# One step in four of a two-layer GRU makes all three gates' sums in one PSUM bank

### Which function is being tuned?

```python
def step(h, xt):                      # xt = x @ Wih.T + bih
    hg = h @ Whh.T + bhh
    xr, xz, xn = jnp.split(xt, 3, axis=-1)
    hr, hz, hn = jnp.split(hg, 3, axis=-1)
    r = jax.nn.sigmoid(xr + hr)
    z = jax.nn.sigmoid(xz + hz)
    n = jnp.tanh(xn + r * hn)
    h_new = (1.0 - z) * n + z * h
    return (h_new, h_new)
```

### What was edited?

Steps with j % 4 != 1 keep r first and in its own bank. The others (j = 1, 5, 9, 13, and by the distance of 20 slots in both layers in the same slots) make n, z and r at once with 16 matmuls of 192 columns into one bank, and r is turned from there. As both banks now need r's biases and projection, the zn pieces of the projection grow from 128 to 192 columns and the r piece stays. On VectorE, layer 0's turning of r comes after the other layer's state scan in these steps.

```diff
+def r_first(j):
+    return j % 4 != 1
...
-        nz_sums = [[banks[2 + l][:, p * 3 * U:(p + 1) * 3 * U] for p in range(2)] for l in range(2)]
+        sums = [[banks[2 + l][:, p * NGATE * U:(p + 1) * NGATE * U] for p in range(2)] for l in range(2)]
...
-        def project_zn(pe, l, p, kt):
+        def project_all(pe, l, p, kt):
             for g in range(NQ):
-                mm = pe.matmul(nz_sums[l][p][32 * g:32 * g + 32, U:], stage[l][:, kt, :], w_x[l][:, kt, g, 0:2 * U],
+                mm = pe.matmul(sums[l][p][32 * g:32 * g + 32, U:], stage[l][:, kt, :], w_x[l][:, kt, g, :],
...
-            for kt in range(KT):
-                for g in range(NQ):
-                    mm = pe.matmul(r_sums[l][p][32 * g:32 * g + B * (j + 1)], state_tile(l, j, kt), w_h[l][:, kt, g, 2 * U:],
-                                   start=False, stop=False, tile_position=(0, 32 * g), skip_group_check=True)
-            mm.then_inc(s["r"], 1)
+            if r_first(j):
+                for kt in range(KT):
+                    for g in range(NQ):
+                        mm = pe.matmul(r_sums[l][p][32 * g:32 * g + B * (j + 1)], state_tile(l, j, kt), w_h[l][:, kt, g, 2 * U:],
+                                       start=False, stop=False, tile_position=(0, 32 * g), skip_group_check=True)
+                mm.then_inc(s["r"], 1)
...
+            width = 2 * U if r_first(j) else 3 * U
             for kt in range(KT):
                 for g in range(NQ):
-                    mm = pe.matmul(nz_sums[l][p][32 * g:32 * g + B * (j + 1), 0:2 * U], state_tile(l, j, kt),
-                                   w_h[l][:, kt, g, 0:2 * U],
+                    mm = pe.matmul(sums[l][p][32 * g:32 * g + B * (j + 1), 0:width], state_tile(l, j, kt), w_h[l][:, kt, g, 0:width],
...
         def dve_turn_r(v, l, t):
-            v.wait_ge(s["r"], j + 1)
+            if r_first(j):
+                v.wait_ge(s["r"], sum(r_first(i) for i in range(j + 1)))
+                at = r_sums[l][p]
+            else:
+                v.wait_ge(s["pe"], j + 1)
+                at = sums[l][p][:, 2 * U:3 * U]
...
-                if t0 is not None:
+                if t0 is not None and r_first(j):
                     dve_turn_r(v, 0, t0)
                 if 0 <= s - 1 - LAG < T:
                     dve_h(v, 1, s - 1 - LAG)
+                if t0 is not None and not r_first(j):
+                    dve_turn_r(v, 0, t0)
...
-                act.activation(nz_sums[l][1 - p], biases[l][:, 0:3 * U], ACT.Identity).then_inc(s["bias"], 1)
+                act.activation(sums[l][1 - p], biases[l][:], ACT.Identity).then_inc(s["bias"], 1)
```

More of the change, by code:

```diff
@@ L292, in place_biases @@
                     strip = slice(32 * g, 32 * g + 32)
-                    pe.matmul(nz_sums[l][p][strip], ones[:, :], w_b[l][:, g, 0:3 * U], start=p == 0, stop=False,
+                    pe.matmul(sums[l][p][strip], ones[:, :], w_b[l][:, g, :], start=p == 0, stop=False,
                               tile_position=(0, 32 * g), skip_group_check=True)
-                    mm = pe.matmul(r_sums[l][p][strip], ones[:, :], w_b[l][:, g, 3 * U:], start=p == 0, stop=False,
+                    mm = pe.matmul(r_sums[l][p][strip], ones[:, :], w_b[l][:, g, 2 * U:3 * U], start=p == 0, stop=False,
                                    tile_position=(0, 32 * g), skip_group_check=True)
@@ L301, in project_r @@
                 for g in range(NQ):
-                    pe.matmul(r_sums[l][p][32 * g:32 * g + 32], stage[l][:, kt, :], w_x[l][:, kt, g, 2 * U:],
+                    pe.matmul(r_sums[l][p][32 * g:32 * g + 32], stage[l][:, kt, :], w_x[l][:, kt, g, U:2 * U],
                               start=False, stop=False, tile_position=(0, 32 * g), skip_group_check=True)
-        def project_zn(pe, l, p, kt):
+        def project_all(pe, l, p, kt):
             for g in range(NQ):
-                mm = pe.matmul(nz_sums[l][p][32 * g:32 * g + 32, U:], stage[l][:, kt, :], w_x[l][:, kt, g, 0:2 * U],
+                mm = pe.matmul(sums[l][p][32 * g:32 * g + 32, U:], stage[l][:, kt, :], w_x[l][:, kt, g, :],
                                start=False, stop=False, tile_position=(0, 32 * g), skip_group_check=True)
@@ L353, in project_at @@
                     pe.wait_ge(sets[l][p]["turn"], 2 * (t % CH) + 2)
-                mm = project_zn(pe, l, 1 - p, kt)
+                mm = project_all(pe, l, 1 - p, kt)
                 if kt == KT - 1:
@@ L380, in turn_xn @@
             v.transpose(n_second[l][p][:, :, :, 2].rearrange("p i b -> p b i"),
-                        blocks(nz_sums[l][p][:, 2 * U:])).then_inc(sets[l][1 - p]["xn"], 1)
+                        blocks(sums[l][p][:, 3 * U:])).then_inc(sets[l][1 - p]["xn"], 1)
         def dve_turn_r(v, l, t):
@@ L386, in dve_turn_r @@
             s = sets[l][p]
-            v.wait_ge(s["r"], j + 1)
+            if r_first(j):
[4 more added lines that the diff above has]
+                at = sums[l][p][:, 2 * U:3 * U]
             if j == CH - 1 and t < T - 1:
                 v.wait_ge(s["go"], 1)
-            v.transpose(r_pre[l][:].rearrange("p i b -> p b i"), blocks(r_sums[l][p])).then_inc(s["turn"], 1)
+            v.transpose(r_pre[l][:].rearrange("p i b -> p b i"), blocks(at)).then_inc(s["turn"], 1)
         def dve_turn_nz(v, l, t):
@@ L398, in dve_turn_nz @@
                 v.wait_ge(sets[l][1 - p]["xn"], 1)
-            v.transpose(n_first[l][:, :, :, 2].rearrange("p i b -> p b i"), blocks(nz_sums[l][p][:, 0:U])).then_inc(s["for_n"], 1)
-            v.transpose(z_pre[l][:].rearrange("p i b -> p b i"), blocks(nz_sums[l][p][:, U:2 * U])).then_inc(s["turn"], 1)
+            v.transpose(n_first[l][:, :, :, 2].rearrange("p i b -> p b i"), blocks(sums[l][p][:, 0:U])).then_inc(s["for_n"], 1)
+            v.transpose(z_pre[l][:].rearrange("p i b -> p b i"), blocks(sums[l][p][:, U:2 * U])).then_inc(s["turn"], 1)
         def dve_n(v, l, t):
@@ L457, in act_r @@
             if j == 1 and places_biases(t):
-                act.activation(r_sums[l][1 - p], biases[l][:, 3 * U:], ACT.Identity).then_inc(s["bias"], 1)
+                act.activation(r_sums[l][1 - p], biases[l][:, 2 * U:3 * U], ACT.Identity).then_inc(s["bias"], 1)
         def act_zn(act, l, t):
@@ L792, in _ @@
                 sp.dma_start(w_b[l][0:1, :, U:NGATE * U], a[f"b_x{l}"]).then_inc(s_bld, 16)
-                sp.dma_start(w_b[l][1:2, :, 0:2 * U], a[f"b_h{l}"][:, :, 0:2 * U]).then_inc(s_bld, 16)
-                sp.dma_start(w_b[l][1:2, :, 3 * U:], a[f"b_h{l}"][:, :, 2 * U:]).then_inc(s_bld, 16)
+                sp.dma_start(w_b[l][1:2, :, 0:3 * U], a[f"b_h{l}"]).then_inc(s_bld, 16)
             for nb in range(1, NTB):
@@ L817, in _ @@
                         mix_input(pe, i, q, kt)
-            pe.wait_ge(s_bld, 16 * 6)
+            pe.wait_ge(s_bld, 16 * 4)
             pe.wait_ge(s_gate, KT + 1)
@@ L826, in _ @@
             for kt in range(KT):
-                mm = project_zn(pe, 0, 0, kt)
+                mm = project_all(pe, 0, 0, kt)
             mm.then_inc(s_x0, 1)
@@ L861, in _ @@
                 v.wait_ge(s_bps, l + 1)
-                v.tensor_copy(biases[l][:, 0:3 * U], nz_sums[l][0])
-                v.tensor_copy(biases[l][:, 3 * U:], r_sums[l][0]).then_inc(s_bsb, 1)
+                v.tensor_copy(biases[l][:], sums[l][0]).then_inc(s_bsb, 1)
             v.wait_ge(s_x0, 1)
@@ L932 @@
         rows = _state_rows if l else _rows
-        arrays[f"w_x{l}"] = rows(_gate_columns(i[f"L0_cond_Wih{l}"], (Z, N, R)))
+        arrays[f"w_x{l}"] = rows(_gate_columns(i[f"L0_cond_Wih{l}"], (Z, R, N)))
         arrays[f"w_h{l}"] = _state_rows(_gate_columns(i[f"L0_cond_Whh{l}"], (N, Z, R)))
-        arrays[f"b_x{l}"] = _gate_columns(i[f"L0_cond_bih{l}"], (Z, N, R))[None]
+        arrays[f"b_x{l}"] = _gate_columns(i[f"L0_cond_bih{l}"], (Z, R, N))[None]
         arrays[f"b_h{l}"] = _gate_columns(i[f"L0_cond_bhh{l}"], (N, Z, R))[None]
```

### Where does the old version spend its time?

How to read it: one execution, slowest core, us unless ns; L and a number is a source line. 1 busy time by engine, 2 the same in 40 slices (tenths; PEclk the granted TensorE clock), 3 DMA queues, 4 the chain that set the end, 5 groups by cost and what they waited for, 6 DMA issues and landing times.

```text
span 2297.9 us, 173684 instructions
## 1 busy us (share of the span) xinstructions
PE 2130.3 (93%) x75884; PEld 1595.9 (69%) x75884; DVE 1838.0 (80%) x11072; ACT 1174.0 (51%) x6589; POOL 541.4 (24%) x2410
## 2 busy tenths in 40 slices
PE   6988999999999999999999999999999999999977
PEld 4666667677776776776777777777777676776754
DVE  4888888887888888887888888888888887888863
ACT  2555555555555555555555555555555554555531
POOL 1222222222222222222222222222222222222210
PEclk9999999999999999999999999999999999999999
DMA  5000000000000000000000000000000000000000
GB/s 208 5 5 5 5 5 5 24 5 5 10 5 24 5 5 10 5 23 5 5 10 23 5 5 10 5 24 5 5 9 5 23 5 5 9 5 23 5 4 30
DMA packets 7820, 33.51 MB, mean 15 GB/s; under 512 B 1344, under 2 KB 3472, under 8 KB 5776
## 3 DMA queue, kind: packets, MB, share of 16 engines
q1 hardware_dynamic: 7056, 22.38, 2.6%
HBM read 20.22 MB, written 2.16 MB: 10 GB/s over the span
## 4 chain that ended last, share of the span: by engine, by line
PE 67%; DVE 18%; ACT 9%; issue 5%; DMA 0%; SPq 0%; POOL 0%; DVEq 0%; POOLq 0%
PE bank L332 30%; PE bank L323 22%; PE bank L267 13%; DVE n_first L399 7%; DVE cells L419 5%; ACT factors L464 5%; ACT cells L468 3%; DVE z_pre L400 2%; DVE r_pre L390 2%; PE bank L307 1%; PE bank L302 1%; ACT act_t L674 1%; DVE bank L408 1%; DVE x L636 0%; PE bank L622 0%
## 5 line engine op out<-in xcount | busy, mean ns | idle before, releaser
L332 PE MATMUL bank<-w_h,cells 128*14 128x128 f32 (+4 forms) x32768 | 1363.5, 274 | 31.3 <-issue 28.8
L323 PE MATMUL bank<-w_h,cells 128*14 128x64 f32 (+4 forms) x32768 | 947.1, 225 | 113.2 <-DVE cells L419 77.8
L323 PEld LDWEIGHTS bank<-w_h,cells 128*14 128x14 f32 (+4 forms) x32768 | 641.8, 113 | 571.4 <-DVE cells L419 514.0
L332 PEld LDWEIGHTS bank<-w_h,cells 128*14 128x14 f32 (+4 forms) x32768 | 885.3, 111 | 66.8 <-issue 61.7
L506 POOL TENSOR_SCALAR cells<-cells 128x4 f32<-128x4 f32 x2048 | 463.5, 226 | 1683.0 <-DVE cells L419 1680.8
L464 ACT ACTIVATE factors<-z_pre 128x4 f32<-128x4 f32 x2048 | 428.0, 209 | 514.3 <-DVE z_pre L400 460.6
L399 DVE STREAM_TRANSPOSE n_first<-bank 128x64 f32<-128x64 f32 x2048 | 607.7, 297 | 99.1 <-PE bank L332 85.2
L456 ACT ACTIVATE n_second<-r_pre 128x4 f32<-128x4 f32 x2048 | 426.3, 208 | 509.9 <-DVE r_pre L390 494.1
L419 DVE TENSOR_TENSOR_SCAN cells<-factors,cells 128x18 f32<-128x18 f32 x2048 | 396.3, 193 | 263.9 <-ACT cells L468 182.4
L390 DVE STREAM_TRANSPOSE r_pre<-bank 128x64 f32<-128x64 f32 x2048 | 480.5, 235 | 45.9 <-PE bank L323 43.1
L400 DVE STREAM_TRANSPOSE z_pre<-bank 128x64 f32<-128x64 f32 x2048 | 427.8, 209 | 0.0
(11 more groups left out here) (90 smaller groups left out, 621.1 us busy)
## 6 DMA issues: line engine op xcount, KB each, us to landing
c_all<-weights SPq DMA_DIRECT2D x8, 1024.0 KB
x_t<-in_x_t SPq DMA_DIRECT2D x4, 512.0 KB, 5.9
w_1e<-in_w_1e SPq DMA_DIRECT2D x1, 2048.0 KB
w_2e<-in_w_2e SPq DMA_DIRECT2D x1, 2048.0 KB
out_y<-y SPq DMA_DIRECT2D x8, 256.0 KB, 2.6
w_x<-in_w_x SPq DMA_DIRECT2D x2, 768.0 KB, 7.8
w_h<-in_w_h SPq DMA_DIRECT2D x2, 768.0 KB, 9.7
w<-in_w SPq DMA_DIRECT2D x3, 512.0 KB
```

The costliest lines, as they stand in the source:

```text
L323: mm = pe.matmul(r_sums[l][p][32 * g:32 * g + B * (j + 1)], state_tile(l, j, kt), w_h[l][:, kt, g, 2 * U:], start=False, stop=False, tile_ ...
L332: mm = pe.matmul(nz_sums[l][p][32 * g:32 * g + B * (j + 1), 0:2 * U], state_tile(l, j, kt), w_h[l][:, kt, g, 0:2 * U], start=False, stop=F ...
```

### What were the times without the change?

| | before |
|---|---|
| time, median of 3 | 2301.77 us (2290.92 to 2302.7) |
| profiled execution: time, span | 2299.69 us, 2297.9 us |
| PE busy | 2130.3 us (93%), 75884 matmuls |
| DVE busy | 1838.0 us (80%) |
| ACT busy | 1174.0 us (51%) |
| granted TensorE clock | 0.996 |
| starts of layer 0's r matmuls in six neighbouring slots | 1013.22, 1015.23, 1017.29, 1019.73, 1021.84, 1024.03 us |
| PE idle ahead of r's matmuls (L323) | 113.2 us, 77.8 of it released by the state scan (L419) |
| PE idle ahead of n and z's matmuls (L332) | 31.3 us, 28.8 of it "issue" |

### What happened to the run time?

New time over old: 0.9717, so faster.

| | before | after |
|---|---|---|
| time, median of 10 runs | 2302.24 us (2290.92 to 2309.29) | 2236.21 us (2232.63 to 2240.92) |
| span of the profiled execution | 2297.9 us | 2236.8 us |
| matmuls; packets of the larger instruction queue | 75884; 594 | 67692; 530 |

The ratio is 0.9717, 95% interval 0.9699 to 0.9734. A slower kernel, 2319 us, had been forecast. The granted TensorE clock was 0.996 in the profiled execution before and 0.994 after, so the clock has no part in it.

A forecast was written before the change was run, and what follows sets the result against it. Each layer's own cycle and TensorE's queue were taken to bound the recurrence nearly evenly, with issue stalls on top. Later r +25 us, wider projection +13 and fewer packets -20 summed to +18: 2319 us, between 2285 and 2348.

The forecast's parts named there:

- the price of the stalls: TensorE's instruction fetch: stalls go with packets at some 0.35 us each, so about 64 fewer packets give -20 us.
- the way to the other side: TensorE's instruction fetch, barely in time: fewer instructions end most stalls, half of 180 us gone, 2250 us; chance of faster 0.24.
- r last in the merged steps: Merged steps' chain: r's transpose and tanh delay n's scan, about 0.15 us a cycle; +25 us after offsets.
- Merging gives TensorE next to nothing: Recurrence matmuls on TensorE: time goes with columns, so merging saves at most 0.05 us where many rows are loaded.
- The wider projection pieces, +13 us: Projection before layer 0's step on a full TensorE: 0.1 us each at 2 of 16 slots, +13 us; layer 1's have slack.

### Why was the prediction wrong?

**The main cause.** The kernel became 2.8% faster (2302.24 to 2236.21 us) because TensorE hardly ever runs out of instructions any more. Its instructions come in blocks of 16 KB, 256 instructions each, nearly all of them loads and matmuls. Each block comes as one packet of the larger instruction queue. Before, 176 stalls of over 0.3 us stood inside groups of weight loads that wait for nothing, between 200 and 2000 us, 101.5 us in all; after, 13 with 7.5 us. They stand at block ends: numbered among TensorE's instructions, all of them fall on the same place of 256. With tiny matmuls added to the changed kernel behind layer 1's step, so that the packets went from 530 back to 592, the time was 1.0096 of the kernel before and 112 stalls were back; with one wide matmul in each of the same places, and 541 packets, it was 0.9808 with 12 stalls.

**The step that failed: the price of the stalls.** The prediction took their whole cost (0.15 to 0.2 us a slot), divided it by the packets (0.35 us each) and took 64 packets off: -20 us. It treated the stalls as proportional to the instructions. They are not: 11% fewer instructions took away 93% of the large stalls (176 to 13). In time, let the usual slots of a chunk of 16 be the sum of the median distances between layer 0's state scans, and the long slots what the means add to it. The long slots fell from 2.02 to 0.47 us a chunk, which is 81 us in the 52 chunks from slot 176 to 1007, where -20 us had been forecast for the whole run. The cost of all stalls had been put too high, if anything (2.02 / 16 is 0.13 us a slot); it is the share that would go that was wrong.

A stall is what is left when TensorE uses up a block faster than the next one arrives. The distances between packets show how near the kernel was to that: hardly any is below 3.3 us in the kernels before and after and in the four variants (1st percentile 3.30 to 3.33), and before, 27% of them were under 3.5 us, after 9%. Before, a chunk had 2365 instructions of TensorE in 32.40 us of usual slots, so 256 lasted 3.5 us; after, it has 2109 in 32.67 us, so 256 last 4.0 us. The time that a block lasts grew by an eighth, from the edge to clear of it: 80% of the blocks were taken up within 1.6 us of their packet's end before, 16% after. Of 483 packets between 200 and 2000 us 176 had a large stall before: most cost nothing, and a mean price hid that.

The prediction did name this as the way to the other side ("fewer of them end most stalls; half of 180 us gone would give 2250 us"), and gave 0.24 to a faster kernel. What decides between the two stood in the trace of the kernel before, in the distances of the packets and the fixed time from a packet's end to a stall's end.

The Trainium skill, "Runtime: NRT & Kernel Launch", section "Instruction fetch mechanics", says that instructions are refilled in 16 KiB blocks of 256, and that fetching is hidden, since dispatch is slower than the refill. The packets of 16,384 bytes agree. That it is hidden does not hold here: a block went in 3.5 us, and the stalls of 101.5 us ended about 1.4 us after a packet's end.

**r last in the merged steps: right.** The prediction said that n's scan would start 0.5 us after the first transpose instead of 0.33, for a cycle longer by 0.12 to 0.15 us. It was 0.52 us in the step read (1027.68 to 1028.20), and the medians of the four merged slots rose by 0.18, 0.17, 0.10 and 0.22 us, somewhat more than forecast. But part of that is given back by the slot behind slot 9: slot 10 went from 2.21 to 1.98. (Slot 12 went from 2.10 to 1.98 too, but with the wider projection alone it was 1.99 already.) Over the chunk the usual slots are 0.27 us longer, about 17 us in all, where +25 and +13 had been forecast for merging and projection together. At equal instructions, the changed kernel with the tiny matmuls added (1.0096) lies 1.1% above the kernel that has the wider projection pieces but no merged step (0.9984), 23 to 26 us by the medians and by the ratios, of which the added matmuls' own TensorE time is a part: it is a ceiling on what merging costs.

**Merging gives TensorE next to nothing: right.** 16 matmuls of 192 columns took 0.84 us from first start to last end (median), 0.03 us less than the two blocks together (0.87).

**The wider projection pieces, +13 us: wrong.** The prediction had them delay layer 0's step by 0.1 us in two slots of 16. With them alone the kernel took 0.9984 (0.9963 to 1.0004) of the time before. The piece stands before layer 0's step on a full TensorE as said, but slots 9 and 12 became shorter by 0.07 and 0.11 us where slots 11 and 13 became longer by 0.13 and 0.05: a delay in one slot is taken back in the next, whose slack of about 0.2 us had been counted only for layer 1. How it is taken back is argued from the medians and was not tested.

### What carries over to other kernels?

Count the instructions of a stretch as well as its columns. Here TensorE stalled in the middle of groups that wait for nothing when 256 instructions lasted 3.5 to 3.6 us (112 to 176 stalls in the kernel before, in the one with the wider projection pieces alone and in the one with tiny matmuls added), and hardly when they lasted 3.9 to 4.0 us (12 to 29 stalls in the changed kernel, in the one with wide matmuls added, and in the kernel before with the mixture's matmuls on the whole array). No run lies between. Such a cost is nearer to a threshold than to a rate, so it must not be spread over the packets: look at how many of the fetches stall, and by how much the time between them exceeds the shortest seen (3.3 us). A merge that lengthens a layer's cycle by 0.15 us may be worth it when it buys that distance. Whether fewer merged steps than one in four would have done was not tested.

### What did the runs show of the hardware that was not expected?

Stalls for instructions end at a fixed time behind the packet: 1.39 to 1.45 us (medians) after its end in the kernels before and after and in the four variants, 5% to 95% within 1.23 and 1.59 us, while the packets themselves took about 1.0 us. What happens in these 1.4 us no view shows. Between 200 and 2000 us no block in any of them was taken up sooner than 1.1 us after its packet's end.

TensorE's blocks of 256 can be found by counting its instructions, since all large stalls but one, in the six kernels together, fall on the same place of 256. Counted so, what had been delivered and not yet started was between 1.0 and 1.92 blocks whenever a packet ended, in all six: never more than two blocks lay ahead of TensorE.

When the mixture's matmuls took the whole array in the kernel before (561 packets, ratio 1.0077), between the recurrence's matmuls of strips, each piece cost up to 0.3 us, 0.12 us going in and 0.2 us coming out (0.55 and 0.63 us against 0.43 and 0.43), although the columns are the same. Part of the 0.12 us can be the wider weight load (about 0.19 us for 128 columns, 0.11 for 32). The Trainium skill, "TensorEngine Tiling (Array Packing)", section "Key Properties", says that a change of the tiling mode drains TensorE; the trace agrees in that the two did not overlap: the loads of the step behind such a piece began with its first matmul (both 1011.14), though its state had been ready since 1010.82.
